# Eight scatters of a batch's routed rows: issued one per unit of attention work, in place of one row

### What does this kernel compute?

```python
def _L0_ffn_ref(tensor, Wr, br, W1, b1, W2, b2):
    logits = jnp.einsum('bsd,de->bse', tensor, Wr) + br
    probs = jax.nn.softmax(logits, axis=-1)
    topv, topi = jax.lax.top_k(probs, NUM_SELECTED)
    gate = jnp.sum(jax.nn.one_hot(topi, NUM_BANKS, dtype=tensor.dtype) * topv[..., None], axis=-2)
    h = jax.nn.relu(jnp.einsum('bsd,edh->bseh', tensor, W1) + b1)
    y = jnp.einsum('bseh,ehm->bsem', h, W2) + b2
    out = jnp.einsum('bse,bsem->bsm', gate, y)
    return out

x = L0_attn_x
x = x + _L0_attn_ref(_layernorm(x, axis=-1), ...)
x = x + _L0_ffn_ref(_layernorm(x, axis=-1), ...)
x = x + _L1_attn_ref(_layernorm(x, axis=-1), ...)
x = x + _L1_ffn_ref(_layernorm(x, axis=-1), ...)
```

### Which lines change?

The scatters get a function for one of them, `put_row`. In the batches' loop, scatter n is issued when the first score tile of unit 19 + n has been computed, with `add_up` between scatters 3 and 4 and the root behind scatter 7. Every scatter now has a semaphore increment ahead of it, where the row had one. The last step of the choice (`h`, the places) moves from unit 19 to 18, and the two halves of `r.scale` from units 28 and 30 to 29 and 31. The closing part still issues each batch's eight in a row.

```diff
--- before.py
+++ after.py
@@ -261,7 +261,7 @@
         self.scaled = sig("r_scaled", T + 1)
         self.turned, self.copied, self.logits = sig("r_turned"), sig("r_copied"), sig("r_logits")
         self.steps, self.exped, self.ranked = sig("r_steps", self.STEPS), sig("r_exped"), sig("r_ranked")
-        self.go = sig("r_go")
+        self.go = sig("r_go", CH * T)
 
     def constants(self, pool, made):
 
@@ -429,15 +429,19 @@
                 step(dve.tensor_tensor(self.gate[:, 1, at], self.gate[:, 0, at], self.ex[:, :, 0], ALU.mult))
             assert self.n == self.STEPS
 
+    def put_row(self, pool, i, n):
+
+        k, t = n // T, n % T
+        if n == 0:
+            pool.wait_ge(*turn(self.scaled, i, T + 1))
+            pool.wait_ge(*turn(self.steps, i, self.PLACED))
+        pool.sem_inc(sem(self.go), 1)
+        pool.indirect_dma_start(self.x_d, bass.IndirectOffsetOnAxis(self.place_i[:, k, t:t + 1], 0),
+                                self.XN[:, t, k, :], None).then_inc(self.put, 16)
+
     def put_rows(self, pool, i):
-
-        pool.wait_ge(*turn(self.scaled, i, T + 1))
-        pool.wait_ge(*turn(self.steps, i, self.PLACED))
-        pool.sem_inc(sem(self.go), 1)
-        for k in range(CH):
-            for t in range(T):
-                pool.indirect_dma_start(self.x_d, bass.IndirectOffsetOnAxis(self.place_i[:, k, t:t + 1], 0),
-                                        self.XN[:, t, k, :], None).then_inc(self.put, 16)
+        for n in range(CH * T):
+            self.put_row(pool, i, n)
 
 
 def layer0_attention(nc, ins, c, r, expert_w1, expert_w2):
@@ -546,7 +550,8 @@
         TAIL = {5: [("at", 0)], 7: [("wo", 0)], 13: [("z", 0)], 14: [("hidden", 0)], 16: [("hidden", 1)],
                 18: [("hidden", 2)], 20: [("hidden", 3)], 22: [("ffn", 0)]}
         ROUTE = {0: [("r_turned", 0)], 2: [("r_logits", 0)], 17: [("r_ranked", 0)]}
-        CHOICES = {3: "a", 6: "b", 8: "c", 9: "d", 10: "e", 14: "f", 17: "g", 19: "h"}
+        CHOICES = {3: "a", 6: "b", 8: "c", 9: "d", 10: "e", 14: "f", 17: "g", 18: "h"}
+        PUTS = {19: 0, 20: 1, 21: 2, 22: 3, 23: 4, 24: 5, 25: 6, 26: 7}
         HIGHS, MIDS = {29: 0}, {31: 0}
         LATE_HIGHS, LATE_MIDS = {1: 1}, {3: 1}
 
@@ -747,10 +752,13 @@
                     norm_root(pool, c, norm, i + 2, 0)
                     bias_tokens(i + 2)
                     norm_root(pool, c, norm, i + 2, 1)
-                if routed:
-                    r.put_rows(pool, i - 2)
+                for u, n in PUTS.items():
+                    if routed:
+                        pool.wait_ge(*turn(scored, i, 2 * u + 1))
+                        r.put_row(pool, i - 2, n)
+                    if tail and u == 22:
+                        add_up(i - 1)
                 if tail:
-                    add_up(i - 1)
                     r.root(pool, i - 1)
                 if n2:
                     split(i + 2, 0)
@@ -1000,9 +1008,9 @@
                             r.choose(dve, i - 2, CHOICES[u], PC)
                         if tail and u == 26:
                             route_measure(i - 1)
-                        if tail and u == 28:
+                        if tail and u == 29:
                             r.scale(dve, i - 1, range(0, 2), opening=not routed)
-                        if tail and u == 30:
+                        if tail and u == 31:
                             r.scale(dve, i - 1, range(2, T))
                         if n2 and u == 16:
                             measure(i + 2, 0)
```

### What does the profiler show before the change?

The page is one execution under the profiler, slowest core; times in us unless marked ns, Lnnn a source line. Parts: engine busy times, 40 slices in busy tenths (PEclk is TensorE's granted clock), DMA queues, the critical chain, the costliest instruction groups (busy, mean ns, idle before and its releaser), DMA issues. The chain is left out here.

```text
span 1959.4 us, 37275 instructions
## 1 busy us (share of the span) xinstructions
PE 1500.3 (77%) x11726; PEld 963.3 (49%) x11726; DVE 1274.2 (65%) x3485; ACT 891.7 (46%) x1807; POOL 681.0 (35%) x774
## 2 busy tenths in 40 slices
PE   1599999999999736995437879988798878324993
PEld 0133333333333325995225656666566655224993
DVE  1577788889888314555227687786877766454555
ACT  0166656656666403553324454554445533102552
POOL 2211232432420232553344333343333400475552
PEclk9989999999999857997559999999999999656997
DMA  4211111111110411224052444434444340411225
GB/s 110 65 42 54 38 51 55 48 52 54 48 58 21 154 73 42 72 71 121 18 160 94 127 121 136 121 112 122 122 141 117 109 135 12 124 48 56 71 72 150
DMA packets 121617, 166.36 MB, mean 85 GB/s; under 512 B 21458, under 2 KB 94962, under 8 KB 120786
## 3 DMA queue, kind: packets, MB, share of 16 engines
q1 hardware_dynamic: 112530, 145.69, 25.8%
q0 software_dynamic: 8896, 18.30, 2.7%
HBM read 116.04 MB, written 47.60 MB: 84 GB/s over the span
## 5 line engine op out<-in xcount | busy, mean ns | idle before, releaser
L944 DVE TENSOR_REDUCE a_M<-a_F 128x1 f32<-128x512 f32 x512 | 326.0, 680 | 59.8 <-PE a_F L1116 57.5
L841 ACT ACTIVATE L_W<-a_ST 128x512 f32<-128x512 f32 x512 | 277.1, 595 | 139.6 <-PE a_ST L1156 136.5
L1739 ACT ACTIVATE c_PT<-c_ST 128x1024 f32<-128x1024 f32 x160 | 163.2, 1020 | 200.6 <-PE c_ST L2046 153.1
L1156 PE MATMUL a_ST<-L_W 74*128 74x512 bf16 x512 | 169.8, 395 | 17.2 <-ACT L_W L841 7.7
L1116 PE MATMUL a_F<-L_W 72*128 72x512 bf16 x512 | 167.3, 401 | 14.4 <-DVE a_M L944 14.4
L2045 PE MATMUL c_ST<-ident,c_SD 128*128 128x128 f32 x512 | 144.8, 283 | 25.0 <-issue 17.2
L1135 PE MATMUL a_PV<-L_W,a_V 128*32 128x512 f32 x1024 | 141.2, 625 | 1.0 <-ACT L_W L841 1.0
L2270 ACT ACTIVATE L_hT<-L_P,L_W1s 128x128 f32<-128x128 f32 x316 | 90.3, 368 | 99.1 <-PE L_P L2398 58.5
L1846 DVE TENSOR_TENSOR c_inc<-c_INC,c_table 128x512 f32<-128x512 f32 x128 | 87.5, 684 | 53.5 <-PE c_INC L2013 44.9
L1156 PEld LDWEIGHTS a_ST<-L_W 74*128 74x128 bf16 x512 | 44.3, 99 | 149.8 <-ACT L_W L841 89.0
L2258 POOL DMA_INDIRECT L_yd<-L_ys,L_di x79 | 85.9, 1087 | 90.5 <-DVE L_ys L2343 88.6
(11 more groups left out here) (367 smaller groups left out, 3633.3 us busy)
## 6 DMA issues: line engine op xcount, KB each, us to landing
c_QS<-c_q SPq DMA_DIRECT2D x32, 504.0 KB
c_QS<-c_rd SPq DMA_DIRECT2D x32, 378.0 KB
L_xg<-L_xd SPq DMA_DIRECT2D x150, 64.5 KB
L_W<-a_q SPq DMA_DIRECT2D x32, 288.0 KB
L_W<-a_k SPq DMA_DIRECT2D x96, 96.0 KB
c_KS<-c_k SPq DMA_DIRECT2D x96, 96.0 KB
L_W<-in_L_w SPq DMA_DIRECT2D x8, 1024.0 KB, 12.4
L_got<-L_yd SPq DMA_DIRECT2D x32, 256.0 KB, 4.4
```

Source lines behind the costliest of these rows:

```text
L841: act.activation(PT[:, j, kk, :], ST[:, kk, :], ACT.Exp).then_inc(sem(exped), 1)
L944: dve.tensor_reduce(M[:, t, h:h + 1], FB[n % BANKS][:, :], AX_X, ALU.max).then_inc(sem(maxed), 1)
L1156: pe.matmul(ST[:, kk, :], KS[0:KR0, h, kt * P:(kt + 1) * P], QS[0:KR0, h, :], start=True, stop=True).then_inc(sem(scored), 1)
L1739: act.activation(PT[:, j, :, :], ST[:, :, :], ACT.Exp).then_inc(sem(exped), 1)
```

### What were the times without the change?

| | |
|---|---|
| time, median of 3 runs (lowest to highest) | 1956.55 us (1949.48 to 1960.58) |
| the profiled execution: time, span | 1961.12 us, 1959.4 us |
| TensorE busy | 1500.3 us (77%), 11726 matmuls |
| VectorE busy | 1274.2 us (65%) |
| ScalarE busy | 891.7 us (46%) |
| GpSimd busy | 681.0 us (35%), 774 instructions |
| the 64 scatters of the first routing (L439) | 62.2 us, 972 ns each |

### What happened to the run time?

The kernel now needs 1.3% more time.

The changed kernel is slower: 1979.26 us (median of 10 runs, 1967.23 to 1983.5) against 1950.4 us (10 runs of the kernel before, 1948.15 to 1960.58, the three of the table above among them). The ratio on record is 1.0127, with a 95% interval of 1.0100 to 1.0155, some 25 us; the quotient of these two medians, 1.0148, lies inside the interval. The profiled execution took 1979.95 us; its span is 1978.2 us.

The account below looks back on a forecast made before the run. The prediction took TensorE to set the pace in the first attention stage, where the change acts. It added 0.7 us for the closing part to 1956.55 us, about 1957 us, with a range of 1949 to 1965.

Parts of the forecast that it names:

- the paced scatters: First attention stage, GpSimd: spreading the eight scatters over units removes no wait that ends a TensorE idle time, 0 us.
- the increments ahead of the scatters: Closing part, eight scatters still in a row: an increment before each may lengthen the 0.31 us gap, 0.7 us in all.
- VectorE does the same work in another order: Routed rows' scaling one unit later, second half ending near 384.3 us, TensorE released by VectorE's last rotation: about 0 us.
- the places of the routed rows are worked out a unit earlier: Last step of the choice, moved from unit 19 to 18 on VectorE: the forecast gave it no term or size.
- the strongest way to a slower end: Scatter gap doubled by the increment, 4.2 us, plus later scaling exposed by 0.72 us in seven batches, 5.0 us: about 1966 us.
- The faster end: Would need scatter transfers to hold up stacking of queries and keys, no wait seen; 5 us gained would give 1951.

### Why was the prediction wrong?

The prediction was 1957 us in a range of 1949 to 1965, no change; the kernel takes 1979.26 us, and the ratio to the kernel before is 1.0127.

**The main cause.** The loss does not come from the scatters but from the VectorE steps that were moved with them. With the scatters paced and the steps back in their old units, the kernel took 0.9997 of the time before (interval 0.9977 to 1.0016); with the steps moved and the scatters in one row, 1.0155 (1.0138 to 1.0172). The moved steps lengthen two waits of TensorE, the engine that sets the pace: from 0.31 to 1.77 us ahead of its transposes of the scaled routed rows, in five batches, and from 0.29 to 1.14 us ahead of a tile of logits, in four. That is 5 x 1.46 + 4 x 0.85 = 10.7 us (a sixth batch adds 0.46 us ahead of the transposes). The rest of the loss (some 25 us in all) goes with stretches at 1.2 GHz: over four batches 18.4 us were lost, of which the waits are 9.2 us; TensorE was busy 286.04 us in place of 273.84 us for the same 1537 matmuls, and the mean granted clock from 200 to 625 us fell from 1.00 to 0.96.

**That the paced scatters cost and give nothing: right.** The last scatter ended at 377.91 us, and GpSimd's routing root behind it started at 379.19 us on VectorE's statistics, as before.

**That the increments ahead of the scatters cost some 0.7 us in the closing part behind the batches: too high, and small.** The 0.05 us for each was a guess that no row carried. The gap between scatters stayed at 0.30 us, and VectorE's idle time behind the row at 6.58 us (6.56 before).

**That VectorE does the same work in another order, for about 0 us, perhaps 0.3 either way: the step that failed.** It took the length of the moved instructions as fixed and looked only at which engine released TensorE. The second half of the scaling of the routed rows (two tiles of 128x256) was put beside a tensor_tensor of GpSimd (388.65 us, 1.16 us long), and took 1.67 us in place of 0.72 us. What had released TensorE before was VectorE's last rotation of the queries, and the prediction read from it that the scaling was off the path; but the rotation stands behind the scaling in VectorE's order, so a later or longer scaling delays it. When GpSimd's instruction was made to wait until the scaling was written, with all else as changed, the half took 0.73 us, the wait fell from 1.77 to 0.83 us and the ratio to 1.0058. So 0.94 us of the 1.46 us are the overlap. The other 0.52 us come with the later place itself: the prediction let the half end 1.1 us later (384.3 in place of 383.21 us), but without the overlap it ended 10.15 us behind the root's start, where it had ended 8.43 us behind it: 1.72 us later, with the rotation now right behind it.

The Trainium skill, "SBUF — State Buffer", section "Who interferes with whom", says that VectorE in a mode with two ports (tensor_scalar and copy can enter one) and GpSimd exclude each other for a whole instruction. The trace agrees: one tile's scaling took 1346 ns beside GpSimd's instruction and 404 ns as a rule, and the half ended 0.47 us behind the end of that instruction. Which mode VectorE was in no run shows.

**That the places of the routed rows are worked out a unit earlier: not priced at all, so put at nothing without a reason.** It put 0.85 us of VectorE work ahead of the row maxima of unit 19, and exactly this shows as TensorE's longer wait ahead of the logits. With only this move left beside the pacing the kernel took 1.0036 (1.0015 to 1.0058).

**That the strongest way to a slower end gives about 1966 us: too low.** It had the exposed half of the scaling at 0.72 us a batch, where the waits grew by 2.3 us, and left out the clock; the 4.2 us that it had for a doubled gap between scatters did not come. (The faster end was summed a little low: 5 us off 1956.55 gives 1951.55, not 1951, which changes nothing.) In the run with the moves alone the granted clock was 1.00 in the 6 us before 366 us, 0.51 in the 7 us after it, and a wait of 1.14 us ended at 366.46 us; two logit tiles took 1.01 us there in place of 0.59 us.

The Trainium skill, "TensorE: Matmul & The Clock Gate", section "What's actually happening", says that a gate sets this clock by how busy the array has been lately. The trace agrees in that the clock was 0.51 behind this wait, but a wait of the same length at 281.61 us after the change left it full.

What stays open is how the waits bring the clock down. Between 200 and 625 us one stretch at 1.2 GHz shows without the moved steps (the kernel before, and the scatters paced alone), four with either of the two moves left out, five with both moves and the scatters in one row, seven with the whole change, and two where the overlap was taken away. So the stretches go with the moves; but of the seven only three begin behind one of the longer waits, and four behind a wait of 0.84 us that the kernel before has in each batch too. No run changes the clock and leaves the waits, so the clock's share is an account by sums and not shown by itself.

### What carries over to other kernels?

A step that is moved "off the path" need not keep its length: look at what VectorE and GpSimd will run at the same time, and at what stands behind the step in its engine's order, not only at who released the waiting engine last. In a stretch where TensorE is busy nearly all the time, a new wait of a microsecond can cost more than its length: in the five kernels here that had such waits, the whole loss was between 1.7 and 2.7 times their sum. When a change bundles a mechanism with moves that make room for it, time each by itself: here the mechanism was worth nothing and the moves cost all.

### What did the runs show of the hardware?

A VectorE tensor_scalar of 128x256 float32 took up to 3.3 times as long beside a GpSimd tensor_tensor (1346 ns where the median is 404 ns). Uses of the tile by line, after the change, with the overlap taken away, and before the change (minimum, median and maximum in ns):

```profile
L321 DVE TENSOR_SCALAR L_XN<-X,L_rmv,L_rrstd x32: 397/404/1346, 230.5 to 730.9; 128x256 f32<-128x256 f32 x32
L318 DVE COPY L_XN<-L_dest x8: 153/376/381, 230.3 to 729.8; 128x8 int32<-128x8 int32 x8
```

```profile
L321 DVE TENSOR_SCALAR L_XN<-X,L_rmv,L_rrstd x32: 395/407/413, 226.5 to 715.5; 128x256 f32<-128x256 f32 x32
```

```profile
L318 DVE COPY L_XN<-L_dest x8: 161/164/175, 231.6 to 711.2; 128x8 int32<-128x8 int32 x8
```

The maximum of the scaling is back at 413 ns without the overlap. The small int32 copy ahead of the first half took 376 ns in the median after the change and 164 ns before; after the change it runs beside another tensor_tensor of GpSimd (L712), and no run took that overlap away. In a TensorE stream that is busy over 90% of the time, stretches at 1.2 GHz were far more frequent with waits of 1.1 to 1.8 us in each batch (seven in 425 us, mean clock 0.96) than without them (one, 1.00).
